# A two-layer network on one core: a third feed-forward unit in every fourth step, and the residual and LayerNorm of layer 1 tile by tile inside layer 0's last steps

## The edit

Every step whose number is a multiple of four has a third unit, so that by the count the last unit stands in step 60 and none behind it, and the last group's down units stand behind the last gate units. ScalarE copies each gate half out of its bank as soon as it is full, and takes the SiLU of both halves at once at the end of the step. The separate block goes: x and the attention output of the first three batches are loaded in steps 60 and 61, and SiLU, product, sum, LayerNorm, transposes and splits are done by tiles at the end of steps 61 to 66 and behind them, by the tables SILU to ADD. Ahead of the loop, the centring of q and k is an order by itself, the first octet's staging stands earlier, and only one dequantisation is done there instead of two. The diff, cut to its core:

```diff
-            ffn += down[4:] + up(GI * (g + 1) + 1)
+            last = up(GI * (g + 1) + 1)
+            ffn += down[4:] + last if g + 2 < NI // GI else last[:4] + down[4:] + last[4:]
...
-        elif (kind, c) != ("G", 0):
+        else:
             del opened[piece[:3]]
-            opened.pop(("G", a, 0), None)
...
-        while piece[3] == 0 and any(kind in ("G", "U") and len(order) - k >= GB - (kind == "G" and c == 0 and ("G", a, 1) not in opened)
-                                    for (kind, a, c), k in opened.items()):
+        while piece[3] == 0 and any(kind in ("G", "U") and len(order) - k >= GB for (kind, a, c), k in opened.items()):
...
-    tail = {(NS, 0): 1, (NS, 1): 2, (NS, 2): 1, (NS + 1, 0): 1, (NS + 1, 1): 1, (NS + 1, 2): 1, (NS + 2, 1): 1}
...
-            if s >= NS:
-                target += tail.get(at, 0)
-            elif s % 2 or p < 2:
-                target += 1
+            if s < NS and (s % 2 or p < 2 or s % 4 == 0):
+                target = min(target + 1, len(ffn))
...
-    previous = 3
+    previous = -1
     for j, (kind, n) in enumerate(jobs):
-        if j < 2:
+        if j < 1:
             continue
         if kind == "gu":
-            free = at["U", n - 2, 1][-1] + 1
+            free = at["U", n - 2, 1][-1] + 1 if n >= 2 else 0
...
+        stage_at = nc.sbuf_base
...
+        s_at = nc.sbuf_base - 3 * 2 * D * 4
+        x1_at = nc.sbuf_base
...
+        s_in = over("s_in", [P, 6, D], s_at)
+        x1 = over("x1", [P, NT, D], x1_at)
+        xn1 = over("xn1", [P, 2, D], stage_at)
...
+        SILU = {61: (0, 4), 62: (4, 8)}
+        WEIGH = {62: (0, 1), 63: (2, 3), 64: (4, 5)}
+        NORM = {63: (0, 1), 64: (2, 3), 65: (4, 5), 67: (6, 7)}
+        TURN = {64: (0, 1), 65: (2, 3), 66: (4, 5), 68: (6, 7)}
+        ADD = {62: (0, 1), 63: (2, 3), 64: (4, 5), 67: (6, 7)}
...
-            return {"G": (gated, NHALF * a + c + 1), "U": (h_full, NHALF * a + c + 1), "D": (added, NT * a + c + 1),
+            return {"G": (gate_copied, NHALF * a + c + 1), "U": (h_full, NHALF * a + c + 1), "D": (added, NT * a + c + 1),
                     "Q": (qT_done, a + 1), "K": (kT_done, a + 1), "OT": (oT_lo, a + 1),
-                    "OUT": (s_copied, SK * a + c + 1)}[kind]
+                    "OUT": (s_copied, SK * a + c + 1) if a < B - 1 else (weighed, 7 + c)}[kind]
...
+                if s == 60:
+                    sp.wait_ge(s_stored, 16 * SK * (B - 1))
+                    sp.wait_ge(deq_lo, len(JOBS))
+                    for b in range(B - 1):
+                        sp.dma_start(s_in[:, SK * b:SK * b + SK, :], d["s0"][b, :, :, :]).then_inc(s_loaded, 16)
+                if s == 61:
+                    sp.wait_ge(gp_full, full_no["U", NI - 1, 1])
+                    for b in range(B):
+                        sp.dma_start(x1[:, b * SK:(b + 1) * SK, :],
+                                     d["x"][b * S:(b + 1) * S, :].rearrange("(j p) n -> p j n", p=P)).then_inc(x1_loaded, 16)
+            for b in range(B):
+                sp.wait_ge(summed, SK * (b + 1))
+                sp.dma_start(d["x1"][b * S:(b + 1) * S, :].rearrange("(j p) n -> p j n", p=P),
+                             x1[:, b * SK:(b + 1) * SK, :]).then_inc(x1_stored, 16)
+            sp.wait_ge(x1_stored, 16 * B)
...
+                for t in TURN.get(s, ()):
+                    if t == 0:
+                        pe.wait_ge(masked, 4 * NS)
+                    ln1.pe_turn(pe, t)
...
-            def silu(it, half):
+            def gate_out(it, half):
                 n = NHALF * it + half
                 gp_in(act, ("G", it, half))
                 if it >= 1:
                     act.wait_ge(h_lo, n - 1)
                 else:
                     act.wait_ge(v_lo, NT)
-                act.activation(act_v[:, half, :], held(("G", it, half)), ACT.Silu).then_inc(gated, 1)
+                act.copy(act_v[:, half, :], held(("G", it, half))).then_inc(gate_copied, 1)
+
+            def silu(it):
+                act.wait_ge(gate_copied, NHALF * (it + 1))
+                act.activation(act_v[:, :, :], act_v[:, :, :], ACT.Silu).then_inc(gated, 1)
 
             def hidden_hi(it, half):
                 act.wait_ge(h_full, NHALF * it + half + 1)
...
+                if b == 2:
+                    for j in range(SK):
+                        for c in range(2):
+                            stage_hi(0, j, c)
...
-                        if kind == "G" and c == 1:
-                            silu(a, 0)
-                            silu(a, 1)
+                        if kind == "G":
+                            gate_out(a, c)
+                            if c == 1:
+                                ready.append(a)
...
+                for it in ready:
+                    silu(it)
+                ready = []
+                if s in SILU:
+                    t0, t1 = SILU[s]
+                    act.wait_ge(added, NT * (NI // GI - 1) + t1)
+                    act.activation(facc[:, t0:t1, :], facc[:, t0:t1, :], ACT.Silu).then_inc(final_silu, t1 - t0)
+                for t in TURN.get(s, ()):
+                    ln1.act_hi(act, t)
...
+            def centre(b, c, j):
+                m, x = 2 * c + j, (qf, kf)[c][:, j, :]
+                if b == 0 and c == 0 and j == 0:
                     dve.wait_ge(lnw_ready, 2)
                 dve.scalar_tensor_tensor(x, x, qk_mv[:, m, 0:1], lnw[:, 2 * c, :], ALU.subtract, ALU.mult).then_inc(centred, 1)
...
-                dve.wait_ge(gated, NHALF * it + half + 1)
+                dve.wait_ge(gated, it + 1)
...
+            def weigh(t):
+                dve.wait_ge(final_silu, t + 1)
+                if t < 6:
+                    dve.wait_ge(s_loaded, 16 * (B - 1))
+                    dve.tensor_tensor(facc[:, t, :], facc[:, t, :], s_in[:, t, :], ALU.mult).then_inc(weighed, 1)
+                else:
+                    gp_in(dve, ("OUT", B - 1, t - 6))
+                    dve.tensor_tensor(facc[:, t, :], held(("OUT", B - 1, t - 6)), facc[:, t, :], ALU.mult).then_inc(weighed, 1)
+
+            def finish(s):
+                for t in WEIGH.get(s, ()):
+                    weigh(t)
+                for t in NORM.get(s, ()):
+                    dve.wait_ge(summed, t + 1)
+                    ln1.dve_stats(dve, t)
+                for t in NORM.get(s, ()):
+                    if t == 0:
+                        gp_in(dve, ("Q", NQ - 1, 0))
+                    ln1.dve_norm(dve, t)
+                for t in TURN.get(s, ()):
+                    ln1.dve_lo(dve, t)
...
-                            s_copy(a, c)
+                            if a < B - 1:
+                                s_copy(a, c)
+                            else:
+                                weigh(6 + c)
...
-                if b == 0:
+                if b == 1:
                     dequant_sub(dve, 0)
-                if b == 2:
-                    dequant_sub(dve, 1)
...
+            def finish(s):
+                for t in ADD.get(s, ()):
+                    pool.wait_ge(weighed, t + 1)
+                    pool.wait_ge(x1_loaded, 16 * B)
+                    pool.tensor_tensor(x1[:, t, :], x1[:, t, :], facc[:, t, :], ALU.add).then_inc(summed, 1)
+                for t in NORM.get(s, ()):
+                    ln1.pool_rstd(pool, t)
...
-                if b == 3:
-                    dequant(pool, "mulh", 1)
-                    dequant(pool, "mul", 1)
...
-                    dequant(pool, "lo", 1)
+                    dequant(pool, "mul", 0)
...
-def combine_and_normalise(nc, sem, d, xnT_h, xnT_l, ident, mhalf, facc):
...
-        combine_and_normalise(nc, sem, d, xnT_h, xnT_l, ident, mhalf, sums)
```

More of the change, by code:

```diff
@@ L325, in layer0 @@
         subbed, deq_hi, deq, deq_lo = (sem("b_" + n) for n in ("subbed", "deq_hi", "deq", "deq_lo"))
-        gated, h_full, h_hi, h_lo, added = (sem("b_" + n) for n in ("gated", "h_full", "h_hi", "h_lo", "added"))
+        gate_copied, gated, h_full, h_hi, h_lo, added = (
+            sem("b_" + n) for n in ("gate_copied", "gated", "h_full", "h_hi", "h_lo", "added"))
+        x1_loaded, s_loaded, final_silu, weighed, summed, x1_stored = (
+            sem("n_" + n) for n in ("x1_loaded", "s_loaded", "final_silu", "weighed", "summed", "x1_stored"))
         ln = LayerNorm(sem, "0", (lambda t: xr[:, t % XB, :], st, mv, ve, rs, mhalf, xn, s_ps, xnT_h, xnT_l, ident))
+        ln1 = LayerNorm(sem, "1", (lambda t: x1[:, t, :], st, mv, ve, rs, mhalf, xn1, s_ps, xnT_h, xnT_l, ident))
+        SILU = {61: (0, 4), 62: (4, 8)}
[3 more added lines that the diff above has]
+        ADD = {62: (0, 1), 63: (2, 3), 64: (4, 5), 67: (6, 7)}
         PLAN = plan_layer0()
@@ L502, in _ @@
             store_qk(1)
+            store_qk(2)
+            store_qk(3)
             load_raw_zs(1)
             load_raw_w(1)
[L505 to L508, removed]
             for s, slot in enumerate(PLAN):
@@ L516, in _ @@
                     for use in done[s][p]:
```

(45 more changed lines are left out.)

## What the kernel has to compute

```python
def reference(...):
    ...
    qkv = jnp.clip(jnp.einsum('bsd,ed->bse', hidden_states, Wqkv), -CLIP_QKV, CLIP_QKV)
    q = _layer_norm(q, q_ln_w, q_ln_b); k = _layer_norm(k, k_ln_w, k_ln_b)   # 32 heads of 16
    scores = q . k * scale + slopes * rel, masked causally; probs = softmax(scores)
    s = (probs @ v) @ Wout.T
    ...
    gate = jax.nn.silu(jnp.dot(x, gate_proj)); up = jnp.dot(x, up_proj)      # weights (int - zero) * scale
    return jnp.dot(gate * up, down_proj)                                     # 512 -> 1792 -> 512
    ...
    x = L0_attn_hidden_states                                                # 4 x 256 x 512
    xn = _layernorm(x); s = _L0_attn_ref(xn, ...); g = _silu(_L0_ffn_ref(xn, ...))
    x = x + s * g
    xn = _layernorm(x); s = _L1_attn_ref(xn, ...); g = _silu(_L1_ffn_ref(xn, ...))
    x = x + s * g
```

## Baseline

| what | us |
|---|---|
| time, median of three runs | 1325.07 |
| time of the profiled execution | 1328.62 |
| its span | 1326.8 |
| PE, DVE, ACT, POOL busy in the span | 1186.5, 858.7, 623.6, 626.5 |
| last matmul of layer 0 starts | 596.88 |
| first matmul of layer 1 starts | 637.11 |
| one SiLU of 128x512 from the bank; one table load on ScalarE | 0.54; 1.28 |
| in the block between: one sum on GpSimd, one power on GpSimd | 1.26, 0.73 |
| there, on VectorE: product, statistics (three orders), normalisation, low part | 0.68, 0.68 + 0.18 + 0.15, 0.69, 0.68 |

### Profiler output for the unedited kernel

How to read it: one execution, slowest core, us unless ns; L and a number is a source line. 1 busy time by engine, 2 the same in 40 slices (tenths; PEclk the granted TensorE clock), 3 DMA queues, 4 the chain that set the end, 5 groups by cost and what they waited for, 6 DMA issues and landing times.

```text
span 1326.8 us, 20476 instructions
## 1 busy us (share of the span) xinstructions
PE 1186.5 (89%) x7000; PEld 957.9 (72%) x7000; DVE 858.7 (65%) x2371; ACT 623.6 (47%) x1521; POOL 626.5 (47%) x480
## 2 busy tenths in 40 slices
PE   4979889888888889992799999999999999999998
PEld 3767666666666667771577888888888888888886
DVE  5875464555545454746586776767767777777677
ACT  3225646455553646532255454454544544544443
POOL 5696653436353443304446354453544536345251
PEclk9989998899998999995899999999999999999999
DMA  5524330214123121005302011020110201102021
GB/s 184 184 93 128 103 121 33 80 48 143 49 80 112 49 80 65 1 9 198 104 14 80 1 43 38 8 72 1 48 33 9 72 1 48 33 13 68 1 80 64
DMA packets 35766, 85.92 MB, mean 65 GB/s; under 512 B 3664, under 2 KB 4304, under 8 KB 35024
## 3 DMA queue, kind: packets, MB, share of 16 engines
q1 hardware_dynamic: 35664, 84.62, 20.0%
HBM read 74.12 MB, written 10.49 MB: 64 GB/s over the span
## 4 chain that ended last, share of the span: by engine, by line
PE 30%; DVE 8%; ACT 5%; POOL 4%; issue 3%; DMA 2%; DVEq 0%; ACTq 0%; POOLq 0%
PE c_gp L143 7%; PE c_gp L145 7%; PE c_gp L144 7%; ACT c_pr L1456 4%; DVE c_cross L1552 3%; PE c_gp L1396 3%; POOL c_w_l L1694 2%; DMA c_w_raw<-in_w 2%; PE c_s_ps L1369 2%; PE c_t_ps L1386 2%; DVE c_p_l L1591 1%; PE c_gp L1400 1%; DVE c_pr L1584 1%; POOL c_q_rot L1704 1%; DVE c_q_rot L1559 1%
## 5 line engine op out<-in xcount | busy, mean ns | idle before, releaser
L143 PE MATMUL c_gp<-xnT_h,c_w_h 128*128 128x512 f32 x384 | 156.0, 406 | 9.2 <-POOL c_w_l L1694 9.2
L145 PE MATMUL c_gp<-xnT_h,c_w_l 128*128 128x512 f32 x384 | 152.7, 398 | 0.0
L144 PE MATMUL c_gp<-xnT_l,c_w_h 128*128 128x512 f32 x384 | 152.7, 398 | 0.0
L874 DVE TENSOR_TENSOR a_pT_l<-a_t_ps,a_pT_h 128x384 f16<-128x384 f32 x128 | 71.2, 556 | 115.3 <-ACT a_pT_h L728 113.0
L1694 POOL TENSOR_TENSOR c_w_l<-c_w_raw,c_w_h 128x512 fp32r<-128x512 f32 x80 | 103.7, 1301 | 71.3 <-ACT c_w_h L1431 71.3
L1456 ACT ACTIVATE c_pr<-c_pr,c_negm 128x128 f32<-128x128 f32 (+1 forms) x256 | 113.0, 443 | 41.5 <-DVE c_negm L1574 41.2
L722 ACT ACTIVATE a_pr<-a_pr,a_negm 128x128 f32<-128x128 f32 (+1 forms) x256 | 98.4, 448 | 70.8 <-DVE a_negm L868 70.7
L1704 POOL TENSOR_TENSOR c_q_rot<-c_q_rot,c_cross 128x512 f32<-128x512 f32 x64 | 82.8, 1294 | 82.2 <-DVE c_q_rot L1559 82.0
L728 ACT CAST a_pT_h<-a_t_ps 128x384 f16<-128x384 f32 x128 | 60.4, 472 | 126.8 <-PE a_t_ps L638 126.8
L1552 DVE TENSOR_TENSOR c_cross<-c_gp,c_sin 64x512 f32<-64x512 f32 x160 | 110.2, 689 | 4.7 <-PE c_gp L145 1.1
L143 PE MATMUL c_gp<-c_w_h,c_oT_h 128*128 128x512 f32 x256 | 105.0, 410 | 8.3 <-DVE c_v_l L1563 8.1
(11 more groups left out here) (181 smaller groups left out, 3266.8 us busy)
## 6 DMA issues: line engine op xcount, KB each, us to landing
c_w_raw<-in_w SPq DMA_DIRECT2D x80, 256.0 KB, 2.7
a_raw_z<-in_gu_z SPq DMA_DIRECT2D x14, 512.0 KB, 3.8
a_raw_s<-in_gu_s SPq DMA_DIRECT2D x14, 512.0 KB, 3.7
a_raw_w<-in_gu_w SPq DMA_DIRECT2D x14, 512.0 KB, 3.8
a_qk<-qk SPq DMA_DIRECT2D x4, 1024.0 KB, 4.8
a_raw_z<-in_dn_z SPq DMA_DIRECT2D x7, 512.0 KB, 3.8
a_raw_s<-in_dn_s SPq DMA_DIRECT2D x7, 512.0 KB, 3.7
a_raw_w<-in_dn_w SPq DMA_DIRECT2D x7, 512.0 KB, 3.8
```

The source lines that it names most:

```text
L143: pe.matmul(out, lh, rh, start=(k == ks[0]), stop=False)
L144: pe.matmul(out, lh, rl, start=False, stop=False)
L145: last = pe.matmul(out, ll, rh, start=False, stop=(k == ks[-1]))
```

## Expected

The prediction took TensorE to bound layer 0's loop of 64 attention steps, but not the stage behind it. Its terms, -27 + 8 - 4 - 2 = -25 us, gave 1300 us, range 1287 to 1312.

## Measured

| what | before | after |
|---|---|---|
| time, median of the runs (us) | 1325.32 | 1343.26 (1339.48 to 1345.85) |
| profiled execution; its span | 1328.62; 1326.8 | 1342.58; 1340.8 |
| first scores of the loop (step 0) | 106.05 | 103.31 |
| first scores of step 61 | 559.25 | 590.92 |
| last matmul of layer 0's output projection ends | 597.28 | 637.33 |

What follows compares the result with a forecast made beforehand.

Steps and rivals of the forecast that it cites:

- The stage goes: Behind layer 0's output projection: of 34.8 us some 8 stay, as six of eight tiles move into the last steps; -27 us.
- VectorE's tile work holds up the last attention chain: Last steps: VectorE takes orders in turn, 20 us for six tiles, so the last attention chain waits; +8 us.
- The units fall into gaps: Layer 0's loop: some of eight units' 11 us fall into TensorE's waits, steps 61 to 63 lose filling; -4 us net.
- The part ahead of the loop: Ahead of layer 0's loop: one dequantisation goes and the first octet is staged earlier; -2 us.
- The late SiLU: Network units: frees banks earlier but holds VectorE's product until the step's end; nothing in sum.
- The named way to slower: Late SiLU's two table loads delay product and mask 2.5 us in each of 14 units: 35 us, 1335 us; slower 0.04.

## Looking back

### Why the prediction was wrong

Forecast were 1300 us, from four terms: the stage behind the output projection goes (-27), its tiles hold up the last steps (+8), the feed-forward units shift into fuller steps (-4), the part ahead of the loop shortens (-2). Measured were 1343.26 us, 18 more than before. **The main cause** is a thing that no term had: units and dequantisations now meet the attention at other places, and in two of them, steps 0 to 7 and step 51, dequantisations come too late: VectorE stands for raw weights that were ordered too late, with orders that TensorE needs behind it in its queue, and GpSimd, which goes on with the same weights, is late for TensorE as well. Steps 0 to 7 took 71.8 us instead of 53.8 and step 51 took 16.7 instead of 8.9, 26 us together (some 3 of them the price of two units more), as much as the whole stage gave back. With the old start alone put back the kernel fell from 1343.3 to 1333.1 us, and with the last dequantisation begun two steps later as well to 1329.7: 13.6 of the 18 us.

- *The stage goes, -27 us.* Right: from the last matmul of the output projection to the first of layer 1 it is 39.8 us before and 13.3 after, -26.6. Between the ends that the forecast took, VectorE's last order on the attention output and the last LayerNorm low part, 34.8 us became 8.1, where 8 were forecast; some 5 us more up to layer 1 are there in both.
- *VectorE's tile work holds up the last attention chain, +8 us.* The mechanism was right, the size half of what it is; the 8 had no working behind them. (VectorE's work on a tile was put at 3.3 us, 20 for six; its orders in the block of the kernel before add up to 3.06, 18 for six, so the miss is not there.) With residual and LayerNorm as a block of their own again, everything else as changed, the last steps took 30.8 us; with the tiles in them, 46.4: +15.6. TensorE's waits for low parts of the probabilities went from 8.3 to 16.1 us by it. The kernel with the block apart took 1350.2 us, so moving the tiles is worth 7 us net. The rows of the last steps of the kernel after show how the orders stand: TensorE's waits there,

```profile
PE a_t_ps L661 <- DVE a_pT_l L922: 16.1, 8, 4.9
```

and one of them, on VectorE's timeline: two products, two statistics and two normalisations come first, with a wait of 0.95 us for GpSimd's power in their midst, and a low part of the probabilities of step 62, which TensorE waits for before it transposes those of step 63, last.

```profile
608.56 1.28 DVE L966 TENSOR_TENSOR sums<-sums,a_s_in 128x512 f32<-128x512 f32 x2
609.76 0.69 DVE L99 BATCH_NORM_STATS2 a_st<-a_x 128x6 f32<-128x512 f32 x1
...
612.80 1.16 DVE L113 TENSOR_SCALAR a_xn<-a_x,a_mv,a_rs 128x512 f32<-128x512 f32 x2 [0.95 <-POOL a_rs L107]
613.88 0.55 DVE L922 TENSOR_TENSOR a_pT_l<-a_t_ps,a_pT_h 128x384 f16<-128x384 f32 x1
```

```profile
614.58 0.87 PE L661 MATMUL a_t_ps<-ident,a_pr 128*128 128x128 f32 x3 [4.92 <-DVE a_pT_l L922]
```

  The step also left out what an idle TensorE costs afterwards: in the last steps the granted clock is 0.60 on the mean (1.00 before), and the first of the projection's matmuls took 0.63 us instead of 0.40. The low clock comes with the units' leaving, not with the tiles: the same steps had 0.61 with the block apart and 0.62 with the units alone moved. The Trainium skill has this on its page "TensorE: Matmul & The Clock Gate", section "What's actually happening": the clock is 2.4 GHz after activity and 1.2 GHz after idleness. The trace agrees on the two levels (the projection's matmuls of 128x512 start 0.43 us apart at first and 0.23 us apart later).
- *The units fall into gaps, -4 us.* The gaps were there: with only the units moved, steps 8 to 50 took eleven units more in 330.0 us instead of 330.9, though an undisturbed step pays 1.46 us for its third unit (step 60 takes 5.39 us with two and 6.85 with three, TensorE busy throughout). (Their size was counted twice: the 66 us that were taken as room were TensorE's wait, 29.8 us, and that of its weight load, 36.2, mostly for the same time; before the change TensorE idled 59 us in all of steps 0 to 62.) At the end of the loop 16 units fewer gave back 6.4 of 23 us, since the attention chain holds the steps there. What failed is that the units' move also moves every dequantisation, which is planned from them. The last one's subtraction came up in VectorE's queue almost 4 us before its load was even issued: VectorE stood 7.4 us, TensorE 6.4. That made the sum of this part +9.4 us by the traces instead of -4, 7.1 of it in step 51, and the old kernel with it alone 1.13% slower (0.68 to 1.59). With that one job begun in step 52 (and the old start) step 51 took 10.3 us and not 17.7, and TensorE idled 1.2 us in it; 3.1 us came back in step 54, and the time fell by 3.5 us, which the intervals alone do not tell from none. The same edit beside the new start gave no clear change (1341 against 1343 us).
- *The part ahead of the loop, -2 us.* It does end 2.7 us earlier, as forecast. But the dequantisation that it sheds is not gone, it opens a queue: each job's load waits for GpSimd to finish the job before. In steps 0 to 7 VectorE waits 21.0 us for raw weights (7.2 before, 11.1 with the start as before and the units moved), and TensorE idles 18.4 us (5.5 and 9.8): 9.7 of them for VectorE's low parts, 3.2 in step 0 for the first dequantised weights themselves, which GpSimd finishes only after the loop has begun, and 3.2 for GpSimd's staging behind the next job. These steps take 71.8 us; with the start as before, and the same units, 58.4. In sum the new start costs 9.1 us up to step 8, where -2 was forecast. The prediction counted the work taken off ahead of the loop and did not ask where it would be waited for.
- *The late SiLU, nothing.* Right as far as the times tell: with the SiLU as before the kernel took 1344.8 us, the same within the intervals, which leave room for a few us either way. The named way to slower, 35 us through the SiLU's table loads, was not the way.

The four terms as measured, -26.57 + 15.57 + 9.36 + 9.05, make +7.4 us of the 14.0 between the two spans. The rest lies mostly in steps 8 to 50, 337.5 us after and 330.9 before. With units moved and early SiLU they took 330.0 us beside the old start and 336.8 beside the new, with the late SiLU 335.5 and 337.5: the new start or the late SiLU alone is followed by most of it, and the two together by hardly more (the kernel with the block apart, which has the same orders up to there, took 335.4, 2.1 less). Why is open. So is whether the change would be even without any such meeting: the best kernel tried was still slower than the one before, by 0.34% (0.10 to 0.58), and its dequantisations were moved in two places only.

### What to carry to other kernels

Whatever an in-order engine awaits from a DMA delays everything behind it in its queue. So when a pipeline's work is placed earlier, the place of each such wait has to be set again, by when its load can be issued and not by when its engine has a slot; look for it in the trace as a long step, not in the busy shares, which hardly moved here. Filler taken from a pipeline's end is given back there only as far as the filler, and not the end's own chain, sets its length (6 of 23 us here), and what is put into its place holds up that chain if it stands ahead of it in the same queue.

### What the runs showed of the hardware

An idle TensorE costs twice. In step 51 it stood 6.4 us and the step took 16.7 us at a granted clock of 0.80; with the same number of units and 1.2 us of idleness it took 10.3 at 1.00. And the last 46 us, with pieces of work between waits of mostly 1.8 to 4.9 us, ran at a mean clock of 0.60, where the same steps ran at 1.00 when the feed-forward units filled them. Without the tiles TensorE idled 11.3 of 30.8 us there, in waits of at most 1.8 us, and the clock was 0.61.
